# Cross-attention block with experts: maximum rows by GpSimd, three projections taken by VectorE, value products in groups of eight

## What was changed

A head's 24 rows of `q_op` move into a strip of 32 partitions of their own (8 rows for the maxima first, then 24). All 8 rows of transposed maxima are at partitions 0 to 7 of every head's slot, and GpSimd writes them there, times a 0/1 column that keeps the head's own two, in place of a transfer (4 or 8 operations a unit); it also clears them, in place of transfers. The ones in the key operand cover 8 rows. Three projections (self keys and queries of batch 0, first half; cross queries of batch 0, first half) go by `split_direct`: VectorE reads PSUM, masks, subtracts and writes the operand itself. `times_v` is called in twos. The written orders of all engines are new; `cut_w1` comes later, and context normalization is in halves.

```diff
+STRIP = 32
+MAX_ROWS = 8
+DIRECT = (("cq", 0, 0), ("sk", 0, 0), ("sq", 0, 0),)
 # sync engine: set_max_rows and zero_max_rows (transfers) are gone
-                at = slice(2 + ROWS * j, 2 + ROWS * (j + 1))
+                at = slice(STRIP * j + MAX_ROWS, STRIP * (j + 1))
 # GpSimd
+            def zero_max_rows(b, i):
+                pool.wait_ge(s2_full, 16 * (b + 1))
+                nc.gpsimd.memset(q_op[0:MAX_ROWS, b, 2 * i:2 * i + 2, :, :].rearrange("p g j c -> p (g j c)").bitcast(F32), 0.0
+                                 ).then_inc(q_zero[b], 1)
+            def set_max_rows(u, k):
+                a, b, groups = UNITS[u]
+                gi, two = k // 2, 2 * (k % 2)
+                wait_read(pool, ("m", u))
...
+                for j in range(two, two + 2):
+                    nc.gpsimd.tensor_scalar(q_op[0:MAX_ROWS, b, groups[gi], j, :],
+                                            negmaxT[:, u % 2, L * gi:L * (gi + 1)].bitcast(F32),
+                                            col[0:MAX_ROWS, MAX_ROW + j:MAX_ROW + j + 1], 1.0, ALU.mult, ALU.mult
+                                            ).then_inc(max_rows, 1)
 # VectorE
+            def split_direct(kind, b, i, gi):
+                item, g, at = (kind, b, i), 2 * i + gi, slice(L * gi, L * (gi + 1))
...
+                link(nc.vector.tensor_scalar(own_part[:, :], m, col[:, bias:bias + 1], col[:, mask:mask + 1], ALU.add, ALU.mult))
+                if kind == "sk":
+                    last = nc.vector.scalar_tensor_tensor(k_self[:, b, g, :], m, col[:, bias:bias + 1],
+                                                          own_part[:, :].bitcast(F32), ALU.add, ALU.subtract)
...
+                for j in range(4):
+                    strip = slice(STRIP * j, STRIP * (j + 1))
+                    last = nc.vector.scalar_tensor_tensor(q_op[strip, b, g, j, :], misc[strip, bank(item), at],
+                                                          col[strip, bias:bias + 1], own_part[strip, :].bitcast(F32),
+                                                          ALU.add, ALU.subtract)
...
-            norm_latents(0); norm_latents(1); context_stats(0); split("sq", 0, 0); context_stats(1); split("sk", 0, 0)
+            norm_latents(0); norm_latents(1); split_direct("sk", 0, 0, 0); context_stats(0); split_direct("sq", 0, 0, 0)
+            split_direct("sk", 0, 0, 1); context_stats(1); split_direct("sq", 0, 0, 1); maxima(0); maxima(1); maxima(2)
 # TensorE
-            pass2(68); pass1(90); pass2(69); times_v(33); pass1(91); fill("m", 10); pass2(70); pass1(92); pass2(71)
+            pass2(71); times_v(32); times_v(33); pass2(72); pass2(73); pass1(88); pass1(89); fill("m", 10); pass2(74)
```

More of the change, by code:

```diff
@@ L25 @@
 W1_STAGE = 2
-(SA_G, SA_B, CQ_G, CQ_B, CKV_G, CKV_B, MOE_G, MOE_B, SA_BV, CA_BV, LO_Q, LO_K) = range(12)
-BIAS = 12
+(SA_G, SA_B, CQ_G, CQ_B, CKV_G, CKV_B, MOE_G, MOE_B, SA_BV, CA_BV, LO_Q, LO_K, MAX_ROW) = range(13)
+BIAS = MAX_ROW + 4
 FC1_B = BIAS + 4 * G
@@ L43 @@
 S1_BANKS, S2_BANKS = 3, 2
[L47 to L52, removed]
+BANKS = """xT.0 sk.0.0 sq.0.0 sq.0.1 cT.0 sk.0.1 ck.0.2 cv.0 xT.1 ck.0.1 sq.1.0 sq.1.1 m.0 sk.1.0 vs.1 ck.0.3 vs.0 sk.1.1
+ck.0.0 m.1 cT.1 ck.1.3 ck.1.0 m.2 oT.0.0.1 oT.0.0.0 cv.1 aT.0.0 ck.1.1 op.0.0 m.3 ck.1.2 yT.0 cq.0.0 cq.0.1
+oT.0.1.0 oT.0.1.1 m.4 aT.0.1 op.0.1 m.5 yT.1 cq.1.0 m.6 cq.1.1 m.7 m.8 m.9 m.10 oT.1.0.0 oT.1.0.1 m.11 aT.1.0
+op.1.0 wT.0 rt.0 oT.1.1.0 gT.0 oT.1.1.1 bb.0 aT.1.1 op.1.1 wT.1 rt.1 gT.1 bb.1"""
+SPLITS = """sq.0.1 sk.0.1 ck.0.2 ck.0.1 sq.1.0 sq.1.1 sk.1.0 ck.0.3 sk.1.1 ck.0.0 ck.1.0 ck.1.3 ck.1.1 ck.1.2 cq.0.1 cq.1.0
+cq.1.1"""
 NORMS = """x.0 x.1 c.0 c.1 y.0 y.1 w.0 w.1"""
@@ L161, in xattn_moe @@
         negmax_ready = sem("negmax_ready")
-        max_rows = [[sem(f"max_rows{k}{j}") for j in range(4)] for k in range(2)]
+        max_rows = sem("max_rows")
+        strips = {n: sem(f"strips_{n[0]}{n[1]}{n[2]}") for n in DIRECT}
         s2_full, probs_ready = sem("s2_full"), sem("probs_ready")
@@ L191, in wait_split, with wait_max_rows @@
         def wait_split(eng, item):
-            eng.wait_ge(split_ready, SPLITS[item] + 1)
-        def wait_max_rows(eng, u, j):
-            eng.wait_ge(max_rows[u % 2][j], 16 * (u // 2 + 1))
+            if item in DIRECT:
+                wait_read(eng, item)
+            else:
+                eng.wait_ge(split_ready, SPLITS[item] + 1)
+        def wait_max_rows(eng, u, heads):
+            eng.wait_ge(max_rows, sum(4 * len(groups) for _, _, groups in UNITS[:u]) + heads)
         def split_parts(item):
@@ L290, in power, with norm_context @@
                 nc.gpsimd.tensor_tensor(rstd[:, n, 0:w], veps[:, n, 0:w], mhalf[:, 0:w], ALU.pow).then_inc(rstd_ready, 1)
-            def norm_context(b):
+            def norm_context(b, half):
                 n = NORMS[("c", b)]
-                power("c", b)
                 pool.wait_ge(rstd_ready, n + 1)
-                for t in range(4):
+                for t in range(2 * half, 2 * half + 2):
                     c = c_sb[:, 4 * b + t, :]
@@ L309, in first_parts @@
                                         ).then_inc(part_ready, 1)
+            def zero_max_rows(b, i):
[6 more added lines that the diff above has]
+                wait_read(pool, ("m", u))
+                if a:
+                    pool.wait_ge(q_zero[b], groups[0] // 2 + 1)
+                else:
+                    pool.wait_ge(wiped[b], groups[gi] + 1)
+                if a and k == 0 and ("cq", b, groups[0] // 2) in DIRECT:
+                    wait_read(pool, ("cq", b, groups[0] // 2))
+                for j in range(two, two + 2):
[3 more added lines that the diff above has]
+                                            ).then_inc(max_rows, 1)
             def cut_w1(e):
@@ new lines, in _ @@
+            first_parts("ck", 0, 1); first_parts("sq", 1, 0); set_max_rows(0, 0); set_max_rows(0, 1); set_max_rows(0, 2)
+            first_parts("sq", 1, 1); set_max_rows(0, 3); first_parts("sk", 1, 0); first_parts("ck", 0, 3)
+            first_parts("sk", 1, 1); first_parts("ck", 0, 0); set_max_rows(1, 0); set_max_rows(1, 1); set_max_rows(1, 2)
+            set_max_rows(1, 3); first_parts("ck", 1, 0); zero_max_rows(0, 1); zero_max_rows(0, 0); set_max_rows(2, 0)
+            set_max_rows(2, 1); set_max_rows(2, 2); set_max_rows(2, 3); first_parts("ck", 1, 3); first_parts("ck", 1, 1)
@@ new lines, in _ @@
+            power("y", 0); add_cross_bias(0); first_parts("ck", 1, 2); set_max_rows(3, 0); set_max_rows(3, 1)
+            set_max_rows(3, 2); set_max_rows(3, 3); first_parts("cq", 0, 1); zero_max_rows(1, 0); zero_max_rows(1, 1)
+            cut_w1(0); set_max_rows(4, 0); set_max_rows(4, 1); cut_w1(1); cut_w1(2); power("y", 1); add_cross_bias(1)
+            set_max_rows(5, 0); set_max_rows(5, 1); cut_w1(3); first_parts("cq", 1, 0); set_max_rows(6, 0)
+            set_max_rows(6, 1); first_parts("cq", 1, 1); cut_w1(4); cut_w1(5); set_max_rows(7, 0); set_max_rows(7, 1)
@@ L349, in _ @@
+            cut_w1(6); cut_w1(7); set_max_rows(8, 0); set_max_rows(8, 1); set_max_rows(9, 0); set_max_rows(9, 1)
+            set_max_rows(10, 0); set_max_rows(10, 1); set_max_rows(11, 0); set_max_rows(11, 1); power("w", 0); power("w", 1)
         @block.scalar
@@ L398, in take @@
                     if u >= 2:
-                        for j in range(4):
-                            wait_max_rows(act, u - 2, j)
+                        wait_max_rows(act, u - 2, 4 * len(UNITS[u - 2][2]))
                     nc.scalar.copy(negmaxT[:, u % 2, 0:n], m[0:8, 0:n]).then_inc(free, 1)
@@ L444, in _ @@
             act.wait_ge(ld_id, 16)
[L445 to L453, removed]
@@ L474, in _ @@
-            take("gT", 1); gelus(21); gelus(22); gelus(23); gelus(24); gelus(25); gelus(26); gelus(27); gelus(28); gelus(29)
-            gelus(30); gelus(31)
+            wipe(0, 0); wipe(0, 1); wipe(0, 2); wipe(0, 3); take("xT", 0); wipe(1, 0); wipe(1, 1); wipe(1, 2); wipe(1, 3)
+            take("sq", 0, 1); take("cT", 0); take("sk", 0, 1); take("ck", 0, 2); take("cv", 0); take("xT", 1)
+            take("ck", 0, 1); take("sq", 1, 0); take("sq", 1, 1); take("m", 0); take("sk", 1, 0); take("vs", 1)
@@ new lines, in _ @@
+            exponentials(0); take("ck", 0, 3); exponentials(1); exponentials(2); take("vs", 0); take("sk", 1, 1)
+            exponentials(3); take("ck", 0, 0); take("m", 1); exponentials(4); exponentials(5); take("cT", 1)
+            exponentials(6); exponentials(7); exponentials(8); exponentials(9); evacuate(0); exponentials(10)
+            exponentials(11); take("ck", 1, 0); exponentials(12); exponentials(13); exponentials(14); exponentials(15)
+            take("ck", 1, 3); evacuate(1); take("m", 2); take("cv", 1); take("aT", 0, 0); exponentials(16); take("ck", 1, 1)
@@ new lines, in _ @@
+            exponentials(17); exponentials(18); exponentials(19); take("m", 3); exponentials(20); take("ck", 1, 2)
```

(111 more changed lines are left out.)

161 lines of the change are left out of this document (41 added, 120 removed).

## The computation

```python
q = _ln(latents, sa_ln_g, sa_ln_b)
x = latents + _mha(q, q, sa_in_w, sa_in_b, sa_out_w, sa_out_b)
qc = _ln(x, ca_q_ln_g, ca_q_ln_b)
kv = _ln(tokens, ca_kv_ln_g, ca_kv_ln_b)
x = x + _mha(qc, kv, ca_in_w, ca_in_b, ca_out_w, ca_out_b)
return _fuse_moe(x, ...)       # norm, router, top 2 of 8, gelu(h @ fc1) @ fc2
```

## Where the time went without the edit

| | before |
|---|---|
| time, median of 3 (us) | 208.47 |
| profiled execution: time / span (us) | 207.61 / 205.8 |
| TensorE products busy (us) | 181.6 (88%) |
| VectorE busy (us) | 113.9 (55%) |
| ScalarE busy (us) | 123.8 (60%) |
| GpSimd busy (us) | 48.4 (24%) |
| chain that ended last, TensorE's share | 62% |

### Its profile

The page is one execution under the profiler, slowest core; times in us unless marked ns, Lnnn a source line. Parts: engine busy times, 40 slices in busy tenths (PEclk is TensorE's granted clock), DMA queues, the critical chain, the costliest instruction groups (busy, mean ns, idle before and its releaser), DMA issues.

```text
span 205.8 us, 3702 instructions
## 1 busy us (share of the span) xinstructions
PE 181.6 (88%) x1272; PEld 124.5 (61%) x1272; DVE 113.9 (55%) x281; ACT 123.8 (60%) x251; POOL 48.4 (24%) x68
## 2 busy tenths in 40 slices
PE   0297569999999958899989999999999999999994
PEld 0174357657364525345544445444599999999993
DVE  2283598999443158999849888433205243503212
ACT  4975306688879730055965776879863454955350
POOL 2199921259668530011200000010000010000000
PEclk9999978999999997999999999999999999999999
DMA  5911110134951001000011000000000000000000
GB/s 100 311 56 38 38 34 6 34 116 151 321 192 69 10 29 48 1 0 5 10 35 38 5 2 1 4 1 0 5 0 0 3 0 3 0 25 5 0 0 25
DMA packets 8282, 8.86 MB, mean 43 GB/s; under 512 B 1408, under 2 KB 5576, under 8 KB 8264
## 3 DMA queue, kind: packets, MB, share of 16 engines
q1 hardware_dynamic: 7560, 8.27, 13.0%
q10 hardware_dynamic: 704, 0.36, 0.7%
HBM read 6.60 MB, written 0.26 MB: 33 GB/s over the span
## 4 chain that ended last, share of the span: by engine, by line
PE 62%; POOL 9%; DMA 7%; DVE 6%; ACT 6%; SPq 5%; issue 3%; ACTq 1%; DVEq 0%
PE s L655 36%; PE avp L655 16%; PE misc L655 7%; DMA w_sb<-w_dram 4%; DVE negmax L516 4%; POOL c_sb L298 3%; POOL part L308 3%; DMA q_op<-q_rows 2%; SPq L249 2%; ACT q_op L405 2%; SPq L231 1%; POOL w_lo L315 1%; PE misc L695 1%; ACT flat L352 1%; SPq L258 1%
## 5 line engine op out<-in xcount | busy, mean ns | idle before, releaser
L516 DVE TENSOR_REDUCE negmax<-s 128x1 f32<-128x512 f32 (+1 forms) x96 | 60.9, 683 | 9.4 <-PE s L655 9.0
L413 ACT ACTIVATE probs<-s 128x512 f32<-128x512 f32 x96 | 54.0, 597 | 19.1 <-PE s L655 18.4
L423 ACT ACTIVATE probs<-s,col 128x256 f32<-128x256 f32 x64 | 25.6, 475 | 21.2 <-PE s L655 21.1
L655 PE MATMUL s<-k_cross,q_op 128*128 128x512 f32 x64 | 28.7, 472 | 2.3 <-DMA q_op<-q_rows 0.5
L290 POOL TENSOR_TENSOR rstd<-veps,mhalf 128x2 f32<-128x2 f32 (+1 forms) x8 | 6.3, 789 | 90.2 <-DVE veps L495 90.1
L655 PE MATMUL s<-q_op,k_cross 128*128 128x512 f32 x64 | 26.0, 434 | 0.3 <-ACT probs L413 0.2
L352 ACT ACTIVATE flat<-misc,col 128x256 f32<-128x256 f32 (+1 forms) x32 | 15.6, 525 | 16.0 <-PE misc L655 14.5
L655 PEld LDWEIGHTS s<-k_cross,q_op 128*128 128x128 f32 x64 | 12.2, 197 | 15.3 <-issue 7.1
L308 POOL TENSOR_SCALAR part<-flat,col 128x512 fp32r<-128x512 f32 x20 | 15.6, 788 | 22.4 <-ACT flat L352 22.4
L655 PE MATMUL s<-wT_hi,w_hi 128*128 128x256 f32 x64 | 19.7, 307 | 0.4 <-issue 0.4
L655 PE MATMUL avp<-probs,v_cross 128*9 128x256 f32 x256 | 19.6, 381 | 0.0
(11 more groups left out here) (92 smaller groups left out, 245.8 us busy)
## 6 DMA issues: line engine op xcount, KB each, us to landing
w_sb<-w_dram SPq DMA_DIRECT2D x16, 256.0 KB, 3.5
q_op<-q_rows SPq DMA_DIRECT2D x32, 48.0 KB
pw<-proj_dram SPq DMA_DIRECT2D x4, 256.0 KB, 6.6
c_sb<-ctx_in_dram SPq DMA_DIRECT2D x2, 256.0 KB, 8.2
q_op<-negmaxT SPq DMA_DIRECT2D x32, 2.0 KB
aw<-attn_w_dram SPq DMA_DIRECT2D x1, 256.0 KB, 8.1
q_op<-negmaxT SPq DMA_DIRECT2D x16, 4.0 KB
out_dram<-x SPq DMA_DIRECT2D x2, 128.0 KB, 1.8
```

The lines of the kernel that those rows point to most:

```text
L413: nc.scalar.activation(probs[:, n % NP_TILES, :], s2[:, n % S2_BANKS, :], ACT.Exp, scale=SCALE).then_inc(probs_ready, 1)
L423: last = nc.scalar.activation(probs[:, 2 * (n % 3) + cp, L * q:L * (q + 1)], fc1_ring[f % 4][:, L * q:L * (q + 1)], ACT.Gelu, bias=c(FC1_B ...
L516: nc.vector.tensor_reduce(dst, scores, AXX, ALU.max, negate=True).then_inc(s1_read, 1)
L655: return nc.tensor.matmul(dst, lhsT, rhs, start=start, stop=stop)
```

## On the chip

| | before | changed |
|---|---|---|
| time, median of 4 runs (us) | 208.91 | 197.36 (196.2 to 197.74) |
| span of the profiled execution (us) | 205.8 | 195.9 |
| TensorE / VectorE busy (us) | 181.6 / 113.9 | 174.5 / 125.0 |
| ScalarE / GpSimd busy (us) | 123.8 / 48.4 | 120.8 / 82.8 |

What follows compares the result with a forecast made beforehand. The prediction took TensorE to bound the kernel after a long start (busy 181.6 of 205.8 us). Its terms, 4 + 4 + 2 - 1 = 9 us off 208.5 us, gave 199.5 us, range 193 to 206 us.

Steps and rivals of the forecast that it cites:

- Start: Before the first maximum: direct PSUM projections take two context blocks (6.3 us) and first transfers off the path; 4 us credited.
- Value products in groups of eight: TensorE's value products: sixteen-instruction groups and one switch less save 0.28 us a pair, some 20 pairs; 4 us credited.
- Transfers gone: Transfers of maximum rows and first cross queries go; of TensorE's 3.16 and 2.02 us idle, 60 to 100 us, 2 credited.
- the mechanism that I named for a slower kernel: GpSimd's rows ordered with weight cuts delay 12 second passes 1 us each, cross-query operations 3 us: about 214 us; slower 0.08.
- VectorE's added work: Added VectorE operations in its full stretch of the cross attention cost 1 us.
- The experts: The last 57 us, dense TensorE work, stay as they are.

## Looking back

### Why the prediction came out right, and for other reasons

The forecast was 199.5 us (193 to 206) against 208.5 us; the kernel takes 197.36 us. The time and the direction were right. The account of it was not, and that its sum came within 2.1 us is luck: it priced three named parts, none of which is worth by itself what it was credited with, and it put the new written orders of the engines at nothing.

The main cause is those orders. The same three parts (rows by GpSimd, direct projections, value products in groups of eight) take 229.19 us with the old orders, 10% more than the kernel before, and 197.36 us with the new ones. Where the old orders had no place for a step of the parts, I chose it.

One piece of the orders was undone alone, TensorE's at the change from self to cross attention. In the changed kernel the projections of the first cross queries and the first six cross score products stand amid the second batch's self attention. With just these moved back behind it, and ScalarE's two reads with them, the kernel takes 206.95 us: 9.6 of the 11.5 us go with this piece. VectorE has 64 maxima of 0.68 us to take in the cross attention. Without this piece it stands half empty between 60 and 80 us (9.0 us of work), with it nearly full (17.6 us).

The piece is needed, but it is not the gain by itself. Undone alone in the changed kernel, GpSimd's rows cost 13.0 us, the groups of eight 7.3 us and the direct projections 5.3 us. With the 9.6 us that makes 35 us, three times the gain, so no share of the 11.5 us belongs to one of them.

- **Start, 4 us credited.** Failed. I took two blocks of context normalization (6.3 us) off the path by the direct projections, but the direct projections and the context statistics on VectorE took their place: the first maximum comes at 21.8 us, before at 21.1 us, and at 19.3 us with all direct projections undone. Nor did both blocks stand ahead of it: before, the second one began at 21.57 us. The first exponential does come 3.0 us earlier than before, but just as early without direct projections (35.0 and 34.7 us), and by the last self unit the lead is gone. With them undone the kernel takes 202.68 us: they do pay, but at the first cross queries (5.1 us at the first cross exponential), where I had hidden them in the 2 us for transfers. There TensorE stood idle for 3.27 us until a transfer of queries had landed, and the granted clock was 0.50 in the 3 us behind that wait; some of the 5.1 us is the place that the test gave to GpSimd's mask.
- **Value products in groups of eight, 4 us credited.** I counted 0.28 us for each pair. In the changed kernel that is near: with groups of four again a unit of two pairs takes 7.17 us in place of 6.75 us, 0.21 us a pair, though the kernel loses more than that (204.62 us). In the kernel before it is nothing: a pair with its run of nine score products takes 3.55 to 3.58 us, the two groups of four with their runs of four and five took 3.58 us. The same grouping alone makes that kernel 1.8% slower, at 210.91 us, though the value products take 4.3 us less, and the cross attention lasts 57.6 us either way. The saving is real only in an order made for it.
- **Transfers gone, 2 us credited.** The sign is wrong by itself. Rows by GpSimd alone, with the old orders, take 222.83 us (7% slower). GpSimd's rows (4 us a self unit) stand in one order with the mask of the context keys and the cuts of expert weights. That is the mechanism that I named for a slower kernel, only larger (223 us, not 214) and in the self attention, not in the cross units' second passes. In the new orders the cuts come late and the first cross queries early, and there the rows pay: by transfers again the kernel takes 210.32 us, in part for the place that the test gave the transfers in the queue. The late cuts alone, without the parts, gain nothing (209.54 us, 0.7% slower); with the parts in otherwise old orders they give 7 us (229.19 to 222.28 us).
- **VectorE's added work, 1 us charged.** Not tested by itself. VectorE is busy 11.1 us longer; between 80 and 100 us, where it was full, it is as full as before (19.08 and 19.10 us), and between 60 and 80 us, in what was its hole, it has 8.4 us more to do.
- **The experts.** I said that they stay; they take 58.3 and 57.0 us.

The failed step of the account is the reading of the profile by parts: I priced each named part against the old order and called the rewritten orders of the engines nothing. All three parts with the old orders take 229.19 us; the sum of my terms for exactly these parts was 199.5 us. The profile before had shown the hole: VectorE was busy for 9.22 us of 20 between 60 and 80 us, and right behind it for 19.10 us of 20. Work that fills a full engine's next stretch and could start in its empty one was a gain by order here. The size of the hole does not give the time, though: with the direct projections undone VectorE had 9.1 us of work in that stretch, with the piece of order undone 9.0 us, and the kernels took 202.68 and 206.95 us.

What stays open: whether the new orders alone, with transfers, without direct projections and with groups of four, would gain. Each part undone in the new order cost 5 to 13 us, which says that these orders need the parts; all three undone together were not run.

### What to carry to other kernels

Where a diff rewrites the orders of the engines, price the order first: look for an engine that is half empty in one stretch and full in the next, and ask whether the diff lets the second stretch's work begin in the first. A part that moves work to an idle engine can cost time while other work stands in front of it, or behind it, in that engine's order: here 222.83 us against 208.2 us. Moving that other work alone need not do: it gave back 7 of 32 us. Gains of parts measured in an old order don't add up to the gain in a new one, and what undoing each part costs in the new order doesn't either.

### What the runs showed of the hardware

An operation of GpSimd on few partitions is not cheap. The 8x256 row operation took 468 ns at the median, the 128x512 mask, with 32 times the elements, 689 ns (697 ns in the kernel before); clearing 8x2048 elements took 1,794 ns. The kind of operation counts as well: normalizing 128x128 took 792 ns. The Trainium skill, GPSIMD Engine Reference, section 3.1 (Elementwise), counts a core's cycles per element and gives 769 ns for 512 elements. The mask of 512 elements a partition stayed a tenth below that here. VectorE gains nothing by few partitions either: a strip of 32x256 took 480 ns, the same operation on 128x256 took 484 ns, so placing queries in four strips costs four full operations.

VectorE and GpSimd can hold each other up. The lines give start, length in us, engine, operation and tiles; first of the changed kernel:

```profile
96.21 1.81 DVE L546 TENSOR_TENSOR q_rows<-flat,part 128x512 fp32r<-128x512 f32 x1
96.19 1.29 POOL L319 TENSOR_TENSOR w_lo<-w_sb,w_hi 128x512 fp32r<-128x512 f32 x1
```

and of the kernel before:

```profile
50.18 1.25 DVE L524 CAST negmax_parts<-negmax 128x16 fp32r<-128x16 f32 x1
49.65 1.75 POOL L315 TENSOR_TENSOR w_lo<-w_sb,w_hi 128x512 fp32r<-128x512 f32 x1
```

The query subtraction, which takes 0.67 to 0.69 us with GpSimd idle, began 0.02 us after a GpSimd operation of 1.29 us and took 1.81 us. The small cast, 0.16 us elsewhere, ended within 0.04 us of the GpSimd operation beside it. It can go the other way too: beside one subtraction of 0.69 us a row operation of GpSimd took 1.00 us. So the cost depends on which operations meet: over all subtractions of this size the mean was 781 ns before and 795 ns after, though GpSimd was busy for 48.4 and 82.8 us. The maxima, which VectorE reads from PSUM, took 683 and 682 ns. The Trainium skill, SBUF — State Buffer, section "Who interferes with whom", says that a VectorE instruction with two SBUF inputs contends with a GpSimd instruction that reads SBUF, and that one with at most one such input does not, outside the two-port modes. The trace agrees for the subtraction and the maxima; the cast has one such input and waited, and no run here shows whether it ran in a two-port mode.
